# Sampling three samples by nine taps on 32-row parts of TensorE, with offsets repeated over the taps by one-hot products

**Trace summary.** One profiled execution on the slowest core, in us unless ns is written; L12 is line 12 of the kernel. 1 busy time (PEld: TensorE's weight loads), 2 busy tenths in 40 slices (PEclk: granted clock), 3 DMA queues, 4 the chain that ended last, 5 costly groups with the idle time before them and its releaser, 6 DMA issues. The chain is left out here.

```text
span 1418.0 us, 26359 instructions; the slowest of 8 cores (1411.1 to 1418.0 us)
## 1 busy us (share of the span) xinstructions
PE 1287.7 (91%) x10082; PEld 694.1 (49%) x10082; DVE 1037.1 (73%) x1883; ACT 869.6 (61%) x1396; POOL 264.9 (19%) x263
## 2 busy tenths in 40 slices
PE   4599819999999999999977989999999999989999
PEld 2445306777777777777744123333333333323444
DVE  5699936777777777777734979889898798823763
ACT  3499916676666666666635036666666666677552
POOL 4734323223232222323112300000000000000000
PEclk9799969999999999999979569999999999999999
DMA  9777579686868687776305300000000000001000
GB/s 201 267 197 232 175 197 217 157 184 152 177 151 185 154 180 160 172 168 140 84 14 157 108 1 1 7 7 1 6 1 7 4 15 18 0 7 29 7 6 12
DMA packets 122155, 140.20 MB, mean 99 GB/s; under 512 B 61571, under 2 KB 117515, under 8 KB 120619
## 3 DMA queue, kind: packets, MB, share of 16 engines
q1 hardware_dynamic: 121166, 137.76, 39.8%
q10 hardware_dynamic: 864, 0.77, 0.2%
HBM read 47.77 MB, written 24.49 MB: 51 GB/s over the span
## 5 line engine op out<-in xcount | busy, mean ns | idle before, releaser
L1602 DVE TENSOR_REDUCE maxima_of_parts<-max_ps 128x1 f32<-128x448 f32 x686 | 383.9, 616 | 53.0 <-PE max_ps L1460 46.0
L1658 ACT ACTIVATE weights<-s_ps 128x768 f32<-128x768 f32 (+1 forms) x400 | 308.7, 823 | 147.5 <-PE s_ps L1475 147.0
L938 DVE CUSTOM_DVE_ANT_1 minus_logits<-logits_ps,bias_table 128x784 f32<-128x784 f32 x196 | 189.9, 970 | 78.3 <-PE logits_ps L816 78.3
L1047 ACT ACTIVATE probs<-minus_logits,minus_max 128x784 f32<-128x784 f32 x196 | 185.6, 947 | 87.8 <-DVE minus_max L938 87.8
L1460 PE MATMUL max_ps<-k_stack,q_stack 96*128 96x448 bf16 (+1 forms) x728 | 237.4, 379 | 1.7 <-DVE maxima_of_parts L1602 1.6
L1475 PE MATMUL s_ps<-q_stack,k_stack 99*128 99x384 bf16 (+1 forms) x800 | 197.8, 334 | 6.7 <-ACT weights L1658 5.9
L1488 PE MATMUL sums_ps<-weights,values 128*32 128x384 f32 (+1 forms) x1600 | 175.2, 509 | 0.7 <-ACT weights L1658 0.3
L697 DVE COPY probs_turned<-turned_ps 128x512 f32<-128x512 f32 x196 | 135.2, 690 | 49.2 <-PE turned_ps L840 49.2
L840 PE MATMUL turned_ps<-identity_w,probs 128*128 128x128 f32 x1176 | 163.6, 275 | 1.3 <-ACT probs L1047 0.9
L1460 PEld LDWEIGHTS max_ps<-k_stack,q_stack 96*128 96x128 bf16 (+1 forms) x728 | 66.9, 97 | 169.2 <-DVE maxima_of_parts L1602 131.4
L840 PEld LDWEIGHTS turned_ps<-identity_w,probs 128*128 128x128 f32 x1176 | 133.6, 141 | 32.3 <-issue 23.7
(11 more groups left out here) (220 smaller groups left out, 1489.3 us busy)
## 6 DMA issues: line engine op xcount, KB each, us to landing
k_window_stack<-k_window_parts SPq DMA_DIRECT2D x294, 196.0 KB, 4.9
scratch_samples<-samples_sb SPq DMA_DIRECT2D x8, 2401.0 KB, 11.3
samp<-scratch_samples SPq DMA_DIRECT2D x49, 392.0 KB, 4.2
off_w_taps<-in_off_w_taps SPq DMA_DIRECT2D x14, 504.0 KB, 10.7
bias_table<-in_bias_table SPq DMA_DIRECT2D x1, 5408.0 KB, 43.9
q_window_stack<-scratch_qw_parts SPq DMA_DIRECT2D x42, 112.0 KB, 4.5
k_stack<-w SPq DMA_DIRECT2D x42, 112.0 KB, 2.3
patch<-in_patches SPq DMA_DIRECT2D x4, 882.0 KB
```

Of the source, the lines that this page charges most:

```text
L938: dve.tensor_tensor_reduce(out=logit[:, g].rearrange("p (h r c) -> p h r c", h=2, c=RS), in0=wide_bank("logits", n, g)[:, :, 0:HS].rearran ...
L1047: act.activation(prob[:, n % 2, g], logit[:, g], ACT.Exp, bias=least[:, n % 2, g:g + 1], scale=-1.0, accum_out=den[:, n % END, g:g + 1]).t ...
L1602: dve.tensor_reduce(most[:, half, i, kc:kc + 1], bank[:, 0:ROWT], AX.X, ALU.max).then_inc(max_out, 1)
L1658: act.activation(prob[:, k % RING, :, 0:width], sps[s % 2][:, :, 0:width], ACT.Exp, scale=float(HC ** -0.5)).then_inc(weights_ok, 1)
```

**Timings so far.**

- time of the profiled execution: 1419.93 us
- span of the slowest core: 1418.0 us
- PE, DVE, ACT, POOL busy: 91%, 73%, 61%, 19%
- first offset products: about 56 us
- from 100 to 120 us: PE, DVE, ACT busy of 20 us: 18.44, 19.93, 19.74
- last copy of samples ends, last store issued: 178.3 us
- first reading of samples by the window stage: 188.88 us
- granted clock, 40 to 70 us / 70 to 160 us / 180 to 190 us: 0.66 / 1.00 / 0.54
- samples stored: 8 parts of 2401 KB

**Reference program.**

```python
def _forward(x, ...):                      # x: group norm of the input, (4, 128, 56, 56)
    q = conv1x1(x, Wq, bq)
    o = q.reshape(B * 2, 64, 56, 56)
    o = dwconv3x3(dwconv3x3(dwconv3x3(o, dw1, 2), dw2, 2), dw3, 2)      # 7 x 7
    o = gelu(batch_norm(o))
    o = conv1x1(o, off_w).reshape(B * 2, 2, NS, NW).transpose(0, 3, 2, 1)  # NS = 28 * 28, NW = 49
    off = tanh(o) * [1 / H, 1 / W] * 2.0
    sg = off + grid                         # grid: every second pixel
    ...
    # bilinear interpolation of x at each place, zero outside
    samp = gather(y0, x0, (1 - wy) * (1 - wx)) + gather(y0, x0 + 1, (1 - wy) * wx) \
         + gather(y0 + 1, x0, wy * (1 - wx)) + gather(y0 + 1, x0 + 1, wy * wx)
    samp = samp.reshape(B, C, NW, NS)
    # behind it: keys and values of the samples, window attention, full attention, experts
```

**Change tried.** A set is now 36 samples: four tiles, each on its own 32 rows of TensorE (27 used: three samples by nine taps), by three shots (k). There are 22 sets, the last partly empty. The mask has three columns and also holds the test for taps outside of the image, in place of two multiplications. Offsets are computed once per sample (36 rows), their tanh is taken there, and three one-hot products (select) repeat them over the taps into PSUM. The sums of a set are 24 products of 27 rows by 147 columns, in two halves; ScalarE copies out tiles 0 and 2, VectorE tiles 1 and 3. The features are written by groups straight from the GELU. The samples are stored in five parts of 144 samples and one of 64; the streamed offset weights are gone.

```diff
-SC = 14
-KP = TAPS * SC
-CHUNKS = NS // SC
-STORES = 8
+SC, SHOTS, TILES = 3, 3, 4
+SET = SC * SHOTS * TILES
+SETS = -(-NS // SET)
+PER = 4
+STORE = PER * SET
+FULL = NS // STORE
+LEFT_OVER = NS - FULL * STORE
+STORES = FULL + 1
...
-                act.activation(front.features[:], gps[:, 0:NW], ACT.Gelu, bias=small[:, 2:3],
-                               scale=small[:, 3:4]).then_inc(feat_ready, 1)
+                act.wait_ge(features_zeroed, 1)
+                for g in range(GROUPS):
+                    rows = slice(GC * g, GC * g + GC)
+                    act.activation(front.by_group[rows, g], gps[rows, 0:NW], ACT.Gelu, bias=small[rows, 2:3],
+                                   scale=small[rows, 3:4]).then_inc(feat_ready, 1)
...
+    FIRST_SETS = (0, 4, 10, 16, SETS)
+    PIECES = len(FIRST_SETS) - 1
...
+        self.mask = m.sb("own_sample", [C, SETS, SHOTS, SC])
+        self.tap_offsets = m.sb("tap_offsets", [C, 2])
+        self.patch = m.sb("patch", [C, SETS, SHOTS, C])
+        self.offw = m.sb("off_w_t", [C, 2, SETS * SET])
+        self.select = m.sb("select_sample", [SET, SHOTS, C])
...
+        RING, CONSTS = 3, 4
+        POOL_FROM = 4
+        HALVES = 2
+        coef = m.sb("coef", [C, RING, SHOTS, GROUPS, NW])
+        shift = m.sb("shift", [C, 2, 2, SHOTS * QW])
+        spread = m.sb("spread", [C, RING, SHOTS, GROUPS, NW, SC])
+        out_sb = m.sb("samples_sb", [C, 2, NW, STORE])
+        tanhs = m.sb("offset_tanh", [SET, 2, 2 * QW])
+        ops = [m.ps(f"off_ps{u}", [SET, 512]) for u in range(2)]
+        wide = m.ps("off_of_taps_ps", [C, 4, 256])
+        sps = [m.ps(f"samples_ps{r}", [C, 512]) for r in range(TILES)]
...
+        def by_pool(q):
+            return max(q + 1 - POOL_FROM, 0)
+
+        def by_dve(q):
+
+            return SHOTS * (q + 1) - by_pool(q)
+
+        def spread_shot(eng, q, k, done):
+            if q >= RING:
+
+                eng.wait_ge(half_mm, HALVES * (q - RING + 1))
+            eng.wait_ge(coef_ok, q + 1)
+            shape = [C, QW, SC]
+            weights = coef[:, q % RING, k].rearrange("p g w -> p (g w)").unsqueeze(2).to_broadcast(shape)
+            mask = front.mask[:, q, k].unsqueeze(1).to_broadcast(shape)
+            eng.tensor_tensor(spread[:, q % RING, k].rearrange("p g w s -> p (g w) s"), weights, mask, ALU.mult).then_inc(done, 1)
+
+        def move_out(eng, copy, q, r, done):
+
+            u, k = divmod(q, PER)
+            eng.wait_ge(half_mm, HALVES * q + r // 2 + 1)
+            if k == 0 and u >= 2:
+                eng.wait_ge(stored[u % 2], DMA * (u // 2))
+            first = SET * k + SHOTS * SC * r
+            out = out_sb[:, u % 2, :, first:first + SHOTS * SC].rearrange("p w (k s) -> p w k s", k=SHOTS)
+            copy(out, sps[r][:, 0:SHOTS * NW * SC].rearrange("p (k w s) -> p w k s", w=NW, s=SC)).then_inc(done, 1)
...
+                    sets = min(PER * (u + 1), SETS)
+                    sp.wait_ge(act_out, 2 * sets)
+                    sp.wait_ge(dve_out, 2 * sets)
+                    if u < FULL:
+                        sp.dma_start(d["samples"][u], out_sb[:, u % 2]).then_inc(stored[u % 2], DMA)
+                    else:
+                        sp.dma_start(d["samples_end"], out_sb[:, u % 2, :, 0:LEFT_OVER]).then_inc(stored[u % 2], DMA)
...
                     for comp in range(2):
...
+                        last = pe.matmul(ops[q % 2][:, QW * comp:QW * comp + QW], front.offw[:, comp, SET * q:SET * q + SET],
+                                         front.by_group[:].rearrange("p g n -> p (g n)"), start=True, stop=True)
                     last.then_inc(off_mm, 1)
 
...
+                def select(q):
+                    pe.wait_ge(tanh_done, q + 1)
+                    if q:
+                        pe.wait_ge(abs_done, 2 * q)
+                    for k in range(SHOTS):
+                        last = pe.matmul(wide[:, k, 0:2 * QW], front.select[:, k], tanhs[:, q % 2], start=True, stop=True)
+                    last.then_inc(select_mm, 1)
+
+                def sums(q, half):
+                    if half == 0:
+                        pe.wait_ge(patch_ok, front.piece_of(q) + 1)
+                        pe.wait_ge(spread_dve, by_dve(q))
+                        if by_pool(q):
+                            pe.wait_ge(spread_pool, by_pool(q))
+                    if q:
+
+                        pe.wait_ge(act_out, 2 * q - 1 + half)
+                        pe.wait_ge(dve_out, 2 * q - 1 + half)
+                    for k in range(SHOTS):
                         for g in range(GROUPS):
...
+                            for r in (2 * half, 2 * half + 1):
+                                rows = slice(32 * r, 32 * r + TAPS * SC)
+                                last = pe.matmul(sps[r][GC * g:GC * g + GC, NW * SC * k:NW * SC * k + NW * SC],
+                                                 front.patch[rows, q, k, GC * g:GC * g + GC],
+                                                 spread[rows, q % RING, k, g].rearrange("p w s -> p (w s)"), start=True, stop=True)
+                    last.then_inc(half_mm, 1)
+
+                pe.wait_ge(front.consts_in, CONSTS * DMA)
+                offsets(0)
+                offsets(1)
+                for q in range(2):
+                    select(q)
+                    offsets(q + 2)
+                for q in range(SETS):
+                    sums(q, 0)
+                    if q + 2 < SETS:
+                        select(q + 2)
+                    sums(q, 1)
+                    if q + 4 < SETS:
+                        offsets(q + 4)
...
+                def tanh(q):
                     act.wait_ge(off_mm, q + 1)
                     if q >= 2:
+                        act.wait_ge(select_mm, q - 1)
+                    act.activation(tanhs[:, q % 2], ops[q % 2][:, 0:2 * QW], ACT.Tanh).then_inc(tanh_done, 1)
+
+                def moves(q):
+                    act.wait_ge(select_mm, q + 1)
+                    if q >= 2:
                         act.wait_ge(coef_ok, q - 1)
...
                     for v in range(2):
 
...
+                        act.activation(shift[:, q % 2, v].rearrange("p (k n) -> p k n", k=SHOTS), wide[:, 0:SHOTS, QW * v:QW * v + QW], ACT.Abs,
+                                       bias=front.tap_offsets[:, v:v + 1], scale=float((H - 1) / H)).then_inc(abs_done, 1)
+
+                def copy_out(q, r):
+                    move_out(act, lambda out, src: act.activation(out, src, ACT.Copy, scale=front.rstd[:, 0:1]), q, r, act_out)
+
+                act.wait_ge(front.consts_in, CONSTS * DMA)
+                tanh(0)
+                tanh(1)
+                moves(0)
+                tanh(2)
+                moves(1)
+                for q in range(SETS):
+                    copy_out(q, 0)
+                    if q + 2 < SETS:
+                        moves(q + 2)
+                    copy_out(q, 2)
+                    if q + 3 < SETS:
+                        tanh(q + 3)
...
+                    dve.wait_ge(hat_done, q + 1)
+                    if by_pool(q - RING):
+                        dve.wait_ge(spread_pool, by_pool(q - RING))
+                    dve.tensor_tensor(coef[:, q % RING].rearrange("p k g w -> p (k g w)"), s[:, 0], s[:, 1], ALU.mult).then_inc(coef_ok, 1)
+
+                def copy_out(q, r):
+                    move_out(dve, lambda out, src: dve.tensor_scalar(out, src, front.rstd[:, 0:1], None, ALU.mult), q, r, dve_out)
+
+                def spread_of(q, k):
+                    if k < SHOTS - 1 or q < POOL_FROM:
+                        spread_shot(dve, q, k, spread_dve)
+
+                dve.wait_ge(front.consts_in, CONSTS * DMA)
                 weights(0)
...
+                for k in range(SHOTS):
+                    spread_of(0, k)
+                weights(1)
+                for q in range(SETS):
+                    if q + 1 < SETS:
+                        spread_of(q + 1, 0)
+                    copy_out(q, 1)
+                    if q + 1 < SETS:
+                        spread_of(q + 1, 1)
+                        spread_of(q + 1, 2)
+                    copy_out(q, 3)
+                    if q + 2 < SETS:
+                        weights(q + 2)
...
-                    sp.dma_start(samp[:, n % RING].rearrange("c (u s) -> c u s", u=STORES),
+                    sp.dma_start(samp[:, n % RING, 0:FULL * STORE].rearrange("c (u s) -> c u s", u=FULL),
                                  d["samples"][:, :, n].rearrange("u c s -> c u s")).then_inc(samp_in[n % RING], DMA)
+                    sp.dma_start(samp[:, n % RING, FULL * STORE:], d["samples_end"][:, n]).then_inc(samp_in[n % RING], DMA)
...
+    taps = np.pad(taps.reshape(B, TAPS, C, NS), ((0, 0), (0, 0), (0, 0), (0, SETS * SET - NS)))
+    patches = taps.reshape(B, TAPS, C, SETS, TILES, SHOTS, SC).transpose(0, 4, 1, 6, 3, 5, 2).reshape(B, TILES, TAPS * SC, SETS, SHOTS, C)
```

(100 more changed lines are left out.)

31 lines of the change are left out of this document (7 added, 24 removed).

**Outcome.** New time over old: 1.0183, so slower.

| | before | after |
|---|---|---|
| profiled execution | 1419.93 us | 1442.65 us |
| span of the slowest core | 1418.0 us | 1440.9 us |
| mean granted clock of the cores | 0.949 to 0.954 | 0.904 to 0.906 |
| median of all runs | 1421.41 us (4) | 1449.82 us (4) |
| ratio, 95% interval | | 1.0183 [1.0108, 1.0258] |

Two of the four runs after the change took 1442.25 and 1442.65 us; in the two others (1456.99 and 1619.35 us) two cores or a whole die ran at a lower clock than the rest, and the ratios and times from here on leave out runs in which a whole die did so.

What follows compares the result with a forecast made beforehand. TensorE was to bound the sampling stage: 22 sets of 4.5 us (99) plus 6 to fill, 105 us against 122. Minus 17, minus 3, plus 3 and a few us faster reading: about 20 us less, 1401 us, range 1383 to 1425.

Steps and rivals of the forecast that it cites:

- about 3 us each per set of 36 samples: Sampling stage: VectorE would need 3.1 us and ScalarE 3.2 us per set, about 70 us each over 22 sets.
- TensorE becomes the limit: Sampling stage: TensorE, at 4.5 us per set, would bound it in place of VectorE and ScalarE; 105 us against 122.
- the longer way of the last store: End of the stage: the last store waits behind one of 3.6 MB, about 14 us instead of 10.5; plus 3 us.
- the window stage to read a few us faster: Start of the windows: larger packets make the reading a few us faster.
- 4.5 us of TensorE per set: Sampling stage: about 3 us for 24 sum products, 1.5 for selecting and offset products; 99 us over 22 sets.
- The pace of 43 ns per pass: Sums of a set: at the pace of a later stage's narrow products they would take 2.1 us; about 3 expected.
- 6 us to fill the stage: Start of the sampling stage: 6 us of filling added to the 99 us of sets, giving 105 us.
- the offset products begin 3 us sooner: Ahead of the sampling stage: without the splitting, the offsets start 3 us sooner; minus 3 us.
- The way to slower that I had named: Sampling stage: row parts don't run side by side, 6 us per set, stage 138 us, about 1434 us; slower 0.14.

**Why the prediction of 1401 us was wrong.**

The forecast was 1401 us, range 1383 to 1425; the kernel took 1442.25, 1442.65 and 1456.99 us.

**What was right.** The prediction said that VectorE and ScalarE, which had bounded the stage, would need only about 3 us each per set of 36 samples and that TensorE becomes the limit. A spread (VectorE's product with the mask) took 0.46 us where 0.51 had been estimated; from 100 to 120 us VectorE was busy for 9.5 us and ScalarE for 7.7, which is 3.0 and 2.5 us per set, both waiting for TensorE, which was busy throughout. It allowed 3 us for the longer way of the last store; on the slowest core it was 1.9. It expected the window stage to read a few us faster; that stage was 2.0 us shorter on the slowest core and not shorter in the mean of the eight cores.

**The step that failed: 4.5 us of TensorE per set, 3 for the sums and 1.5 for the selecting and offset products.** A set took 6.4 us, 3.35 for the sums and 3.06 for the others. The 3 us came from durations of products in the kernel before, one from a stretch with a granted clock of 1.00 and one averaged over the window stage, most of it at 1.00; the 1.5 us came from no row. The pace of 43 ns per pass was that of passes of 128 columns, and those of the sums have 147, so the 2.1 us named beside the 3 should have been about 2.35. And nothing was said of whether the new products would be granted that clock. They were not: from 60 us to the end of the stage the clock was 0.50. At 1.00 the same 24 sum passes took 0.98 us and the six selecting passes 1.26 us; at 0.50 they took 1.75 and 2.33. Two halves of sums, one selecting group and the offset products are 3.5 us at 1.00, an estimate from start to start in the runs that reached it (0.91 + 0.92, 1.18, 0.46). So at full clock the sums had been priced too high (1.8 us, not 3), and the selecting and offset products about right (1.6, not 1.5). From the first sums to the last copy the stage took 132.4 us where 22 sets of 4.5 us make 99, and 18.6 us more than before. At 3.5 us per set it would have been about 77 us and the time near 1387 us, an estimate, inside the range of the prediction. The clock alone is enough to explain the miss, but part of that agreement would have been luck: the sums priced too high would have hidden the fill below, priced too low.

**The main cause, shown from both sides: products that fill few rows of TensorE leave it at 1.2 GHz (a granted clock of 0.50), however busy its records are.**
- In the kernel before, the sums cut from 126 rows to 27 and the offset products from 128 to 36 (three quarters of the multiplications left out), with every count, length and wait kept, held the clock at 0.50 and the time rose from 1419.93 to 1480.18 us.
- In the changed kernel, the sums over 128 rows instead of 27, in the same number and with the same columns (each then takes in the other three tiles), ran at 1.00 from 80 us on, and the time fell from 1442.65 to 1414.61 us, although the row parts no longer ran side by side.
- In the changed kernel with its results kept, the selecting products on 128 rows and one more product of 128 rows by 256 columns ahead of each half of the sums brought the clock to 1.00 and the time to 1411.1 us, with more work; with the wider selecting products alone it was 1443.0 us and 0.50. The added products were not run without the wider selecting products.
- It is not the gap ahead of the stage: with TensorE kept at work in it by 18 products of 128 rows the stage began at 1.00, the clock fell to 0.50 within 4 us of its first sums, and the time was 1444.25 us.
- It is not idle time of TensorE: from 100 to 120 us the kernel before kept 1.00 with 18.44 us busy of 20, and the changed kernel stayed at 0.50 with 20.00.

What stays open: whether the rows filled decide, or that a product addresses only a part of the array's rows; what the columns do; and how much full work is needed.

The page "TensorE: Matmul & The Clock Gate" of the Trainium skill says (Part 1: The HAM clock gate) that the clock is set "based on how busy the PE has been recently" and that activity releases it. Read as the busy time of the profile, this case disagrees: TensorE's records left no idle time from 80 to 190 us and the clock stayed at its low level. The runs above fit if busy means how much of the array works, and not whether an instruction is in it; they do not show how it is measured.

**A second step that failed: 6 us to fill the stage.** From the first offset products to the first sums it took 20.1 us on every one of the eight cores, and 14.6 us on every core of the kernel before. (Its first offset products are at 49.90 us on the slowest core, not at about 56 us as the table of the profile before has it.) The prediction had the offset products begin 3 us sooner, as VectorE no longer splits the features; they began 4.3 us sooner in the mean of the cores (50.65 to 46.38 us), so that term was right. On the slowest core they began only 1.1 us sooner. The first sums were 1.2 us later in the mean, 4.5 us on the slowest core (64.52 to 68.97 us); by the forecast they would have come at 59 us (56 less 3, plus 6).

The longer fill is VectorE's: its first product of 294 elements took 5.18 us and its first three spreads 5.93 us, against 0.47 us for the one and about 0.4 to 0.5 for each of the others later on. GpSimd was subtracting the means from the patches until 67.8 us, with no pause; before the change VectorE met the same work there, and one product took 4.0 us. "GPSIMD Engine Reference" of the Trainium skill (1. Specifications) names SBUF interfaces shared with VectorE, with contention for VectorE instructions in a two-port mode or with two SBUF inputs. The trace agrees for the products, which have two inputs. An operation with one input was slow there as well (4.01 us against 0.46), and no run shows in which mode it worked. No run changed GpSimd's work alone, so this is read from the traces and not tested.

The rest of the 4.5 us is chance. On the slowest core two operations of VectorE on one element per row took 2.04 us each instead of 0.16, beside GpSimd's building of the diagonals, and the columns of the means came 2.7 us later than before. On the seven other cores of the same run both took 0.16 us; in the kernel before one or both took 1.1 to 2.0 us on six cores, and 0.16 on the slowest.

**The way to slower that I had named was another one.** I had feared that products in different row parts don't run side by side, at 6 us per set and 1434 us. They do: 24 passes of the sums took 0.98 us on 27 rows each and 1.72 us on 128 rows at the same clock of 1.00. "TensorE: Matmul & The Clock Gate" of the Trainium skill says (Part 3: Packing small matmuls) that products placed in different row and column groups of the array run concurrently, and the trace agrees. A time near the feared one came about by a different mechanism, the clock.

**What to carry to other kernels.**

A duration of a TensorE product holds only for the clock of the stretch from which it is read. Before adding up products that fill a part of the array, ask whether the new stage keeps the full clock; here a smaller amount of work on 27 of 128 rows took 6.4 us per set at 0.50 and would take about 3.5 us at 1.00, an estimate. When a stage becomes bound by TensorE and its clock is low with no idle time, look at the rows filled, and try a full product in between; price it from the trace first, as twice as much of it cost nearly all that it had won. Work of GpSimd can land on a short critical chain of VectorE: look for operations there that take 2 to 5 us and 0.2 to 0.5 elsewhere. Before a difference of a few us is read off the slowest core, look at the same points on all cores: here 3 of 4.5 us were that core's own.

**What the runs showed of the hardware that I had not expected.**

- The clock fell from 1.00 to 0.50 in the middle of TensorE work that the profile shows as uninterrupted (76 to 78 us of the run with the gap filled by full products), and stayed there for over 100 us with 10.00 us busy in every 10.
- Adding work made the kernel faster: 1411.1 us with one full product of 256 columns ahead of each half of the sums, 1443.0 without.
- The gain did not grow with the amount added: with 512 columns the time was 1439.34 us, since a set took 5.4 us instead of 4.5, and two of the eight cores rose to 1.00 only at 102 and 110 us, the others at 73 to 76.
- Beside GpSimd's subtraction on 128 rows VectorE's product of 294 elements took 5.18 us, and 0.47 elsewhere: eleven times as long.
